# Rotating the two queries of a unit together, in operations of 1024 columns over two PSUM banks

### What is the reference?

```python
def _lightning_attn_block(x):                    # 4 sequences x 256 tokens x 256
    q, k, v = x @ wq.T, x @ wk.T, x @ wv.T       # 16 query heads, 4 key/value heads, 128 wide
    q, k = _rope(q), _rope(k)                    # x * cos + concat(-x2, x1) * sin
    # chunked scan; equal to ((q @ k.T) * decay[lag]) @ v, with lag >= 0
    ...
    return o @ wo.T

def _L0_ffn_ref(x):
    hidden = silu(x @ W1.T) * (x @ W3.T)
    return fwht(hidden) @ W2.T                   # Walsh-Hadamard transform over 1024

x = x + _lightning_attn_block(_layernorm(x))
x = x + _L0_ffn_ref(_layernorm(x))
```

### What does the change do?

From unit 5 on, the two queries that a unit projects are rotated as a pair: swap, cosine, sine, sum, high part and low part are each one operation of 1024 columns (the swap, two of 64 partitions) over both banks or both slots, and each waits for both queries. The eight PSUM banks become one tensor, and the order of a pair is chosen so that its first query lies in bank 0. ScalarE makes the high part of a key before the pair's swap, where it stood between the swaps of the two queries. GpSimd makes the pair's low part ahead of the key's sum. Keys and the queries of units 0 to 4 keep operations of 512 columns.

```diff
-        bank = [ctx.enter_context(nc.psum_tensor(f"bank{i}", [P, 512], F32)) for i in range(8)]
+        banks = ctx.enter_context(nc.psum_tensor("bank", [P, 8, 512], F32))
+        bank = [banks[:, i, :] for i in range(8)]
...
+        pair = queries(u)
+        if u >= FIRST_UNIT and len(items) % 2:
+            pair = pair[::-1]
+        PAIR_OF[u] = pair
...
+        def rope_before(r):
+            return r - 2 if r < PAIRED else r - 1
...
# ScalarE
+            def swap_pair(u):
+                r, n = (min(m[i] for i in PAIR_OF[u]) for m in (ROPE_NO, LIN_NO))
+                act.wait_ge(lin_full, n + 2)
+                wait_rope_sum(act, rope_before(r))
+                h = P // 2
+                act.activation(rope_b[0:h, :, :], banks[h:P, 0:2, :], ACT.Copy)
+                act.activation(rope_b[h:P, :, :], banks[0:h, 0:2, :], ACT.Copy).then_inc(swapped, 2)
+
+            def high_pair(u):
+                r = max(ROPE_NO[i] for i in PAIR_OF[u])
+                wait_rope_sum(act, r)
+                act.activation(q_hi[:, pair_slot(u), :, :], qk[:, :, :], ACT.Copy).then_inc(rope_hi, 2)
...
                     fill(key(u - 1) + turned(u - 1))
-                    for item in before[:1]:
-                        high_rope(item)
+                    if u == FIRST_UNIT:
+                        high_rope(before[0])
+                    elif before:
+                        high_pair(u - 1)
                     high_p(u, S_FIRST0)
-                    for item in before[1:]:
-                        high_rope(item)
+                    if u == FIRST_UNIT:
+                        high_rope(before[1])
                     high_o(u - 1, 1)
                     high_p(u, S_SECOND)
-                fill(values(u)[:2] + queries(u)[:1])
-                for item in key(u - 1) if u else []:
+                fill(values(u)[:2])
+                for item in key(u - 1):
                     high_rope(item)
-                fill(queries(u)[1:])
+                if queries(u):
+                    swap_pair(u)
                 high_p(u, S_FIRST1)
...
# GpSimd
+            def add_pair(u):
+                r = max(ROPE_NO[i] for i in PAIR_OF[u])
+                pool.wait_ge(rope_parts, r + 1)
+                wait_rope_low(pool, r - 2)
+                pool.tensor_tensor(qk[:, :, :], rope_a[:, :, :], rope_b[:, :, :], ALU.add).then_inc(rope_sum_pool, 2)
+
+            def low_pair(u):
+                r = max(ROPE_NO[i] for i in PAIR_OF[u])
+                pool.wait_ge(rope_hi, r + 1)
+                pool.tensor_tensor(q_lo[:, pair_slot(u), :, :], qk[:, :, :], q_hi[:, pair_slot(u), :, :].bitcast(F32),
+                                   ALU.subtract).then_inc(rope_lo_pool, 2)
...
-                    for item in before[:1]:
-                        low_rope(item)
+                    if u == FIRST_UNIT:
+                        low_rope(before[0])
+                    elif before:
+                        low_pair(u - 1)
                     if u % PAIRS == 3:
                         inverse_deviation(u // PAIRS + 2, slice(0, TT))
                     for item in key(u - 1):
                         rope_add(item)
-                    for item in before[1:] + key(u - 1):
+                    for item in (before[1:] if u == FIRST_UNIT else []) + key(u - 1):
                         low_rope(item)
-                for item in queries(u):
-                    rope_add(item)
+                if queries(u):
+                    add_pair(u)
...
# VectorE
+            def rotate_pair(u):
+                r = max(ROPE_NO[i] for i in PAIR_OF[u])
+                dve.wait_ge(swapped, r + 1)
+                wait_rope_sum(dve, r - 2)
+                flat = [m.rearrange("p s (b t) -> p (s b) t", b=BH) for m in (banks[:, 0:2, :], rope_a[:, :, :], rope_b[:, :, :])]
+                cos2, sin2 = (m[:].unsqueeze(1).broadcast_to([P, 2 * BH, SEQ]) for m in (cos_sb, sin_sb))
+                dve.tensor_tensor(flat[1], flat[0], cos2, ALU.mult).then_inc(lin_free, 2)
+                dve.tensor_tensor(flat[2], flat[2], sin2, ALU.mult).then_inc(rope_parts, 2)
...
-                fill(values(u)[1:2] + queries(u))
+                fill(values(u)[1:2])
+                if queries(u):
+                    rotate_pair(u)
```

More of the change, by code:

```diff
@@ L73 @@
 LOW_ON_DVE = (1, 0, 2, 3)
+FIRST_UNIT = 5
 START = [("X", 0, k) for k in range(KD)] + [("K", 0, 0), ("Q", 0, 0), ("Q", 0, 1), ("V", 0, 0), ("V", 0, 1), ("V", 0, 2), ("V", 0, 3), ("Q", 0, 2), ("Q", 0, 3)]
@@ L116, in unit_chunk, with ordered @@
             12: CHUNK_NO[("w1", 1)], 13: CHUNK_NO[("w3", 1)]}.get(u)
-LIN = START + [i for u in range(UNITS) for i in values(u)[:2] + queries(u) + values(u)[2:] + key(u) + turned(u)]
+def ordered():
+    items = list(START)
+    for u in range(UNITS):
+        items += values(u)[:2]
+        pair = queries(u)
+        if u >= FIRST_UNIT and len(items) % 2:
+            pair = pair[::-1]
+        PAIR_OF[u] = pair
+        items += pair + values(u)[2:] + key(u) + turned(u)
+    return items
+PAIR_OF = {}
+LIN = ordered()
 LIN_NO = {item: n for n, item in enumerate(LIN)}
@@ L122 @@
 ROPE_NO = {item: n for n, item in enumerate(ROPE)}
+PAIRED = min(ROPE_NO[i] for i in PAIR_OF[FIRST_UNIT])
 V_NO = {item: n for n, item in enumerate(i for i in LIN if i[0] == "V")}
@@ L132 @@
 W2_TILES = 4
-FIRST_UNIT = 5
 def build(nc, x, wk, wv, wq, wo, w1, w3, w2, cos, sin, decay, ident, hadamard, out):
@@ L258, in lin_bank, with rope_slot, pair_slot @@
             return bank[n] if n < len(bank) else bank[n % 2]
+        def rope_slot(item):
+            return (ROPE_NO[item] if ROPE_NO[item] < PAIRED else LIN_NO[item]) % 2
+        def rope_before(r):
+            return r - 2 if r < PAIRED else r - 1
+        def pair_slot(u):
+            return ((u + 2) % PAIRS) % 2
         def rope_dst(item):
@@ L603, in _ @@
                     scores(u, S_FIRST1)
-                    fill(values(u)[1:2] + queries(u))
+                    fill(values(u)[1:2] + PAIR_OF[u])
                 if u:
@@ L679, in swap @@
                 if r >= 2:
-                    wait_rope_sum(act, r - 2)
+                    wait_rope_sum(act, rope_before(r))
                 h = P // 2
-                act.activation(rope_b[0:h, r % 2, :], lin_bank(n)[h:P], ACT.Copy)
-                act.activation(rope_b[h:P, r % 2, :], lin_bank(n)[0:h], ACT.Copy).then_inc(swapped, 1)
+                act.activation(rope_b[0:h, rope_slot(item), :], lin_bank(n)[h:P], ACT.Copy)
+                act.activation(rope_b[h:P, rope_slot(item), :], lin_bank(n)[0:h], ACT.Copy).then_inc(swapped, 1)
+            def swap_pair(u):
+                r, n = (min(m[i] for i in PAIR_OF[u]) for m in (ROPE_NO, LIN_NO))
+                act.wait_ge(lin_full, n + 2)
+                wait_rope_sum(act, rope_before(r))
+                h = P // 2
[5 more added lines that the diff above has]
+                act.activation(q_hi[:, pair_slot(u), :, :], qk[:, :, :], ACT.Copy).then_inc(rope_hi, 2)
             def high_rope(item):
@@ L690, in high_rope @@
                     act.wait_ge(s_full, 3 * read_by + 3)
-                act.activation(rope_dst(item)[0], qk[:, r % 2, :], ACT.Copy).then_inc(rope_hi, 1)
+                act.activation(rope_dst(item)[0], qk[:, rope_slot(item), :], ACT.Copy).then_inc(rope_hi, 1)
             def high_p(u, s):
@@ L877, in rope_add @@
                 if r >= 2:
-                    wait_rope_low(pool, r - 2)
-                pool.tensor_tensor(qk[:, r % 2, :], rope_a[:, r % 2, :], rope_b[:, r % 2, :],
+                    wait_rope_low(pool, rope_before(r))
+                pool.tensor_tensor(qk[:, rope_slot(item), :], rope_a[:, rope_slot(item), :], rope_b[:, rope_slot(item), :],
                                    ALU.add).then_inc(rope_sum_pool, 1)
@@ L885, in low_rope @@
                 pool.wait_ge(rope_hi, r + 1)
-                pool.tensor_tensor(lo, qk[:, r % 2, :], hi.bitcast(F32), ALU.subtract).then_inc(rope_lo_pool, 1)
+                pool.tensor_tensor(lo, qk[:, rope_slot(item), :], hi.bitcast(F32), ALU.subtract).then_inc(rope_lo_pool, 1)
+            def add_pair(u):
[8 more added lines that the diff above has]
+                                   ALU.subtract).then_inc(rope_lo_pool, 2)
             def low_weights(n):
@@ L1050, in rotate_cos @@
                 if r >= 2:
-                    wait_rope_sum(dve, r - 2)
-                src, a = (m.rearrange("p (b t) -> p b t", b=BH) for m in (lin_bank(n)[:], rope_a[:, r % 2, :]))
+                    wait_rope_sum(dve, rope_before(r))
+                src, a = (m.rearrange("p (b t) -> p b t", b=BH) for m in (lin_bank(n)[:], rope_a[:, rope_slot(item), :]))
                 dve.tensor_tensor(a, src, cos_sb[:].unsqueeze(1).broadcast_to([P, BH, SEQ]),
@@ L1059, in rotate_sin @@
                 dve.wait_ge(swapped, r + 1)
-                b = rope_b[:, r % 2, :].rearrange("p (b t) -> p b t", b=BH)
```

(9 more changed lines are left out.)

### Where does the old version spend its time?

The page is one execution under the profiler, slowest core; times in us unless marked ns, Lnnn a source line. Parts: engine busy times, 40 slices in busy tenths (PEclk is TensorE's granted clock), DMA queues, the critical chain, the costliest instruction groups (busy, mean ns, idle before and its releaser), DMA issues.

```text
span 265.9 us, 4254 instructions
## 1 busy us (share of the span) xinstructions
PE 260.6 (98%) x1506; PEld 228.1 (86%) x1506; DVE 204.3 (77%) x339; ACT 167.7 (63%) x282; POOL 141.6 (53%) x102
## 2 busy tenths in 40 slices
PE   7998999999999999999999999999999999999995
PEld 6877788888989889788988889898898879988895
DVE  4999999999979898679899787995477984153333
ACT  3896997977897666655876868974362551043230
POOL 3067874878889366335687897899329100000000
PEclk9999999999999999999999999999999999999999
DMA  6952242032220000000020020200000001100002
GB/s 214 333 222 81 80 159 81 17 140 81 79 79 2 2 1 0 2 0 2 0 79 0 2 79 2 81 0 2 0 0 2 0 0 42 40 0 2 0 0 79
DMA packets 5779, 13.23 MB, mean 50 GB/s; under 512 B 640, under 2 KB 2816, under 8 KB 5760
## 3 DMA queue, kind: packets, MB, share of 16 engines
q1 hardware_dynamic: 5040, 12.26, 13.2%
q10 hardware_dynamic: 720, 0.72, 0.8%
HBM read 11.93 MB, written 1.05 MB: 49 GB/s over the span
## 4 chain that ended last, share of the span: by engine, by line
PE 87%; DVE 9%; issue 2%; ACT 1%; POOL 0%; DVEq 0%; POOLq 0%
PE bank L333 29%; PE bank L334 28%; PE bank L335 27%; PE bank L363 2%; PE bank L349 1%; DVE v_hid L1042 1%; DVE w_lo L1023 1%; DVE rope_b L1117 1%; DVE rope_a L1053 1%; DVE stats L978 1%; DVE rope_b L1061 1%; DVE x_sb L1141 1%; DVE xn L1009 1%; DVE xt_lo L1036 0%; DVE w_lo L1137 0%
## 5 line engine op out<-in xcount | busy, mean ns | idle before, releaser
L879 POOL TENSOR_TENSOR qk<-rope_a,rope_b 128x512 f32<-128x512 f32 x34 | 47.2, 1390 | 32.4 <-DVE rope_b L1061 32.2
L333 PE MATMUL bank<-xt_hi,w_hi 128*128 128x512 f32 x140 | 55.2, 395 | 1.0 <-DVE v_hid L1042 0.9
L334 PE MATMUL bank<-xt_lo,w_hi 128*128 128x512 f32 x140 | 54.7, 391 | 0.0
L335 PE MATMUL bank<-xt_hi,w_lo 128*128 128x512 f32 x140 | 54.5, 389 | 0.0
L886 POOL TENSOR_TENSOR q_hid<-qk,q_hid 128x512 fp32r<-128x512 f32 x29 | 39.2, 1362 | 9.5 <-ACT q_hid L691 9.4
L698 ACT ACTIVATE p_hi<-bank 128x512 fp32r<-128x512 f32 x48 | 28.7, 598 | 14.3 <-DVE bank L1093 13.3
L333 PE MATMUL bank<-w_hi,o_hi 128*128 128x256 f32 x128 | 36.2, 283 | 0.0
L334 PE MATMUL bank<-w_lo,o_hi 128*128 128x256 f32 x128 | 36.2, 283 | 0.0
L335 PE MATMUL bank<-w_hi,o_lo 128*128 128x256 f32 x128 | 36.2, 283 | 0.0
L1061 DVE TENSOR_TENSOR rope_b<-rope_b,sin_sb 128x512 f32<-128x512 f32 x40 | 36.0, 900 | 0.0
L1053 DVE TENSOR_TENSOR rope_a<-bank,cos_sb 128x512 f32<-128x512 f32 x40 | 27.4, 685 | 9.9 <-ACT rope_b L683 9.3
(11 more groups left out here) (90 smaller groups left out, 615.6 us busy)
## 6 DMA issues: line engine op xcount, KB each, us to landing
w_raw<-in_w SPq DMA_DIRECT2D x6, 512.0 KB, 3.2
decay_sb<-in_decay SPq DMA_DIRECT2D x4, 512.0 KB, 4.3
w_raw<-in_wo SPq DMA_DIRECT2D x4, 512.0 KB, 3.7
w_raw<-in_wq SPq DMA_DIRECT2D x3, 512.0 KB, 3.3
out<-x_sb SPq DMA_DIRECT2D x6, 128.0 KB, 1.8
w_raw<-in_wv SPq DMA_DIRECT2D x1, 512.0 KB, 5.6
x_sb<-in_x SPq DMA_DIRECT2D x2, 256.0 KB, 6.1
w_raw<-in_wk SPq DMA_DIRECT2D x1, 384.0 KB, 6.0
```

Source lines behind the costliest of these rows:

```text
L333: pe.matmul(o, a_hi, b_hi, start=first, stop=False, skip_group_check=shared)
L334: pe.matmul(o, a_hi, b_lo, start=False, stop=False, skip_group_check=shared)
L335: return pe.matmul(o, a_lo, b_hi, start=False, stop=last, skip_group_check=shared)
L879: pool.tensor_tensor(qk[:, r % 2, :], rope_a[:, r % 2, :], rope_b[:, r % 2, :], ALU.add).then_inc(rope_sum_pool, 1)
```

### How fast was the old version?

| what | before |
|---|---|
| time, median of 3 runs | 268.0 us (267.76 to 268.05) |
| span of the profiled execution | 265.9 us |
| TensorE busy | 260.6 us, 98% of the span |
| VectorE busy | 204.3 us, 77% |
| ScalarE busy | 167.7 us, 63% |
| GpSimd busy | 141.6 us, 53% |
| granted TensorE clock | full in all 40 slices |

### What happened to the run time?

Change in run time: +7.2%.

The changed kernel takes 287.25 us (median of 4 runs, 286.45 to 288.11) against 268.02 us: ratio 1.0724, 95% interval 1.0696 to 1.0753, so 19.2 us slower. The forecast was 278 us, 271.5 to 284. The profiled execution has a span of 285.9 us, 20.0 us above before. Ratios and intervals here leave out runs that took over 1.5% longer than the fastest of the same kernel, at a lower clock.

The account below looks back on a forecast made before the run. The prediction took TensorE to bound the kernel where the change acts. Losses in units 5, 7, 9, 11 and 13, together about 11 us with none won back, led to a forecast of 278 us, range 271.5 to 284.

Parts of the forecast that it names:

- TensorE bounds this stretch: From 140 to 160 us TensorE is busy for all 20.00 us, so less work on other engines saves nothing.
- The sizes of the operations of 1024 columns: Per pair: GpSimd operation 2.40 us against two of 1.30, ScalarE 1.05 against 0.60, swaps 1.05, multiplications at least 1.2.
- The key's chain: Unit 11: k_hi ends near 151.6 us instead of 149.43, p_lo comes 3 to 4 us late, k_lo about 2.
- The sum of the units: Losses: unit 5 1 to 2 us, 7 2 to 3, 9 about 1, 11 and 13 3 to 4 each; about 11.
- What counts is the slack of the tiles that it reads: Other engines can only make TensorE wait for tiles it reads; in unit 11 p_lo and k_lo have no slack.
- Units 5 and 13: Unit 5 loses 1 to 2 us; unit 13, with weights ahead of the key, 3 to 4 us.
- The clock was taken as full throughout: TensorE runs at the full granted clock from 140 to 160 us; no loss from a clock drop was included.
- The way to "not slower": TensorE's wait lets other engines catch up, less contention shortens the 1.75 us sine product; stays 268.0 us, chance 0.05.

### Why was the prediction wrong?

The direction was right; the size was not: 278 us (271.5 to 284) was forecast and 287.25 us measured, 19.2 us lost instead of 10. (k_hi and k_lo are the high and low part of the key, p_lo is the low part of the masked scores; a stop is idle time of TensorE. Units 5, 7, 9, 11 and 13 make a k_hi, the even ones do not.)

- **TensorE bounds this stretch, so that less work elsewhere gains nothing and every delay is paid.** Right. From 140 to 160 us TensorE had been busy for 20.00 us at full clock; after the change every other engine is less busy in total and TensorE is idle for 1.6 us of the same window.
- **The sizes of the operations of 1024 columns.** Right: two swaps of 1.02 us, cosine and sine 1.22 each, sum 2.39, low part 2.44, high part 1.06.
- **The key's chain: k_hi and k_lo come late behind the pair's sum and low part, and the swap behind k_hi makes p_lo late.** Right in mechanism, and nearly in time. In unit 11 k_hi was forecast to end at 151.6 us; it ended at 162.63, which is 151.4 when the 11.2 us that TensorE had by then lost are taken off. TensorE waited 1.41 us for k_lo and 1.26 us for p_lo, where 3 to 4 us in all were forecast. With the new order alone, without a paired operation, the kernel lost 5.0 us, and with the paired sum, high and low part as well 8.0 us.
- **The sum of the units.** The forecast's own terms for units 5, 7, 9, 11 and 13 add up to 10 to 14 us, 12 in the middle, where it wrote about 11 and then 10 above before. The places in the traces give 1.8, 2.0, 0.7, 2.9 and 3.1 us, 10.5 in all, so these units came out nearly as forecast. In part that is luck, since two of them stopped for another reason than the one given. The even units and the clock stood in the sum at nothing, and they are the miss: 5.6 and 3.0 us, and another 0.9 us for a late low part of a value.
- **"What counts is the slack of the tiles that it reads."** This step failed. TensorE also needs banks to write into. The next key, value or transpose takes banks 0 and 1, and those are free only when the cosine product has read them. One query used to be swapped and multiplied while the second was projected; in the pair, two swaps of 1.02 us and a cosine product of 1.22 us all follow the second projection, about 3.6 us with the hand-overs where no k_hi is in front. The next item comes 1.4 us behind the projections in unit 8, where 2.03 us of TensorE were idle, and 2.5 us behind them in units 6, 10 and 12, with about 1 us idle each. The forecast named none of these stops. They were 5.0 us of waiting and were gone in the kernel with swap, cosine and sine single.
- **Units 5 and 13, forecast at 1 to 2 and 3 to 4 us for a late p_lo.** The sizes were right (1.8 and 3.1 us) and the tile was wrong: TensorE stopped in both before the transposes, for a bank. The delay of k_hi is a part of that stop, for with the new order alone (no paired operation) the longest stop before the transposes was already 1.3 us.
- **The clock was taken as full throughout.** This term was missing. Behind the stops of 2.03 and 2.91 us the clock fell to its lower level (1.2 GHz) for about 3.4 us each, at a cost of about 1.5 us each. With 19 additional products in these two stops the clock stayed full and the kernel took 285.06 us, less than with TensorE idle. The Trainium skill, page "Perfetto Trace Analysis", section "Matmul Optimizations", says that the matmul engine scales its power with utilization and wants its matmuls back to back. The granted clock in the two traces agrees: full throughout where TensorE was 98% busy, at half behind the two longest stops after the change.
- **The way to "not slower", by catching up and less contention.** It did not come about, though half of its premise did: the pair's sine product no longer runs into GpSimd's work (1.22 us for 1024 columns each time, against up to 1.75 us for 512 before). The key's sine product of unit 9 did so more than before: beside the pair's low part of 2.40 us it took 2.77 us, where it had taken 1.18.

**The main cause of the 19.2 us is the paired swap and rotation.** With swap, cosine and sine single again and all else of the change kept, the kernel took 275.77 us, 8.0 us above before: 11.2 of the 19.2 us were gone (11.5 by the medians). With these kept paired, and sum, high part and low part single in their old order (k_hi still ahead of the swap), it still took 282.16 us, 14.3 above before. The paired front holds both PSUM banks until the whole pair is swapped and multiplied, which stopped TensorE, and it also makes the sum and the tiles behind it later: with it single, TensorE's waits for a bank fell from 9.5 to 2.7 us and those for k_lo and p_lo from 5.1 to 2.2 us. The other 8.0 us are the order around the key (5.0 us, shown alone) and the paired sum, high part and low part (3.0 us, the difference of two runs). The clock is a small part, and not one of the front alone: filling the stops gave back 2.2 us by the medians, while with the front single three of four runs still had a mean clock of 0.994, as one stretch at half clock gives, and with the order alone two of four. At full clock the order loses 4.1 us (271.9 us, two runs), the paired back 2.1 more (273.97 us, one run) and the paired front 11.1 more (285.06 us, stops filled). The parts are not independent: with the swap alone single, or the cosine alone single, most of the time stayed lost (283.73 us in the one run at full clock, and 285.24 us). The waits suggest why: late k_hi holds back ScalarE in the odd units, and a bank that comes earlier lets TensorE reach the wait for k_lo sooner. That does not account for all of the 11 us that the three gave together.

Not tried: the paired front in the old order, with k_hi behind the swap or between other work; cosine and sine single with the swap paired; and another bank for the item behind the pair, which alone would separate the bank from the later tiles. All eight banks are in use.

### What carries over to other kernels?

Fusing operations of the helper engines saved nothing here, where TensorE was saturated, and joined two hand-overs into one that waits for the later item. In such a kernel, list for each fused operation not only the tiles that TensorE reads from it but also the banks that it frees, with the time from the last projection to the release set against the time to the next write. The Trainium skill, page "Perfetto Trace Analysis", section "Optimizing Scalar/DVE Operations", has both sides of it: larger operations can help where the engine is saturated, and where Scalar or Vector are not saturated but cause bubbles on others, breaking instructions up may finish work sooner. Here VectorE was 77% busy and ScalarE 63%, and this case agrees: with swap, cosine and sine as single operations the kernel is 11.5 us faster, and TensorE waits less. Waits that lie behind one another hide each other, so read a loss from runs that undo one part, not from the table of waits alone.

### What did the runs show of the hardware that was not expected?

- A single stop of TensorE of 2.03 us, in a stretch that was otherwise full, was followed by a fall of the granted clock from 1.00 to 0.50. It came 1.3 us after TensorE had started again and lasted some 3.4 us. With only the cosine single, a stop of 2.90 us had the fall 0.7 us before its end, and the clock stayed at half for some 6.8 us. Stops of up to 1.6 us in the changed kernel had none behind them, but with swap and rotation single the clock fell once behind several stops of at most 1.3 us that lay close together (unit 13). Of the four runs of the changed kernel two had a mean clock of 0.988 and two of 0.994, so whether it falls behind a given stop differs from run to run.
- One long operation is only a little cheaper than two short ones here. From start to start a cosine product takes 1.14 us for 1024 columns against 0.61 us for 512, so two short ones take 1.22 us; a swap of 64 partitions takes 1.04 us against 0.61 us.
- VectorE and GpSimd slowed each other, and in two places of the trace before the one that had started later paid. There, a sine product of 512 columns that began at 151.30 us, 0.09 us after a sum on GpSimd, took 1.75 us and ended 0.55 us after that sum. One that began at 149.42 us, 0.09 us before k_lo on GpSimd, took 0.68 us, and k_lo took 1.74 us. In the kernel after, k_lo took 1.26 us.
